# A three-layer cross-product tower on one core: how chunk 0's first outer products are fed, when the second half of w1 is loaded, and where x1 is split

## The edit

It does four things. (1) In the first half of chunk 0, nine of the 17 tiles (items 0 to 4) are still picked by TensorE; the other eight come from DRAM in two loads of four tiles. For that, the first half of `xg` is stored to the scratch as soon as it is gathered. (2) The second half of w1 is no longer loaded at the start, but issued by ScalarE after it has copied the first `xi`. (3) `WARM` goes from 36 to 54. (4) VectorE splits the second half of chunk 0's x1 at the start of batch 7, ahead of that batch's scaling and adding, and no longer behind them.

```diff
-FITEMS = 1 + (T0 - 1) // QT
+PICKED = 5
+FITEMS = PICKED + (T0 - 1 - QT * (PICKED - 1)) // HT
-WARM = 36
+WARM = 54
...
+def first_tiles(r):
+    return item_tiles(r) if r < PICKED else list(range(HT * (r - PICKED) + QT * (PICKED - 1), T0 - 1))[:HT]
...
             def load_xs(n, s, tiles, cols, ring):
-                if n >= FITEMS + ZRING:
+                if n >= PICKED + ZRING:
                     sp.wait_ge(z_ready, n - ZRING + 1)
...
+            sp.wait_ge(gathered[0][0], 16 * GATHERS // 2)
+            store_x0(0, 0, x0_first_stored[0])
+            sp.wait_ge(x0_first_stored[0], 32)
+            for r in range(PICKED, FITEMS):
+                load_xs(r, 0, first_tiles(r), half_cols(0), xs_half)
+
             sp.wait_ge(gathered[0][1], 16 * GATHERS // 2)
-            store_x0(0, 1, x0_first_stored)
-            sp.wait_ge(x0_first_stored, 32)
+            store_x0(0, 1, x0_first_stored[1])
+            sp.wait_ge(x0_first_stored[1], 32)
...
-            for half in range(2):
+
+            def load_w1(half):
                 fs = slice(half * FIELDS // 2, (half + 1) * FIELDS // 2)
                 act.dma_start(w1_raw[:, fs, :], w1[:, fs, :]).then_inc(w1_loaded[half], 16)
+
+            load_w1(0)
...
             act.wait_ge(xi_picked, 1)
             nc.scalar.activation(xi[:, 0, half_cols(0)], xi_ps, ACT.Copy).then_inc(xi_first_ready, 1)
+
+            load_w1(1)
             copy_first_x0t(0)
...
             for r in range(FITEMS):
-                make_first(r)
-                if r in (2, 4, 6):
-                    rest_of_w1(3 + r // 2 - 1)
-            for p in range(6, W1P):
+                if r < PICKED:
+                    make_first(r)
+                else:
+                    multiply(r, HT, xi[:, 0, half_cols(0)], xs_half, z_half)
+                if r in (2, 4):
+                    rest_of_w1(2 + r // 2)
+            for p in range(5, W1P):
                 rest_of_w1(p)
             split_x1(0, half_cols(0), 1, 0)
...
+                    if k == 0 and j == BATCHES // 2 - 1:
+                        split_x1(0, half_cols(1), 2, CB // 2)
                     dve.wait_ge(y_act, 3 * jj + 1)
                     dve.wait_ge(y_done, 4 * jj + 4)
...
-                    if k == 0 and j == 7:
-                        split_x1(0, half_cols(1), 2, CB // 2)
...
-            for r in range(FITEMS):
+            for r in range(PICKED):
                 pick(r)
...
-            for r in range(FITEMS - 2, FITEMS):
+            for r in range(PICKED - 2, FITEMS):
                 use_first(r)
```

More of the change, by code:

```diff
@@ L184, in cin_tower @@
         gathered = [[sem(f"gathered_{i}_{m}") for m in range(2)] for i in range(GC)]
-        x0_first_stored = sem("x0_first_stored")
+        x0_first_stored = [sem(f"x0_first_stored_{m}") for m in range(2)]
         xi_picked = sem("xi_picked")
@@ L302, in _ @@
                     if k == GC:
-                        pool.wait_ge(x0_first_stored, 32)
+                        pool.wait_ge(x0_first_stored[1], 32)
                     else:
@@ L462, in multiply @@
             def multiply(n, tiles, left, right, into):
-                dve.wait_ge(xs_loaded[n % ZRING], 16 * ((n - FITEMS) // ZRING + 1))
+                dve.wait_ge(xs_loaded[n % ZRING], 16 * ((n - PICKED) // ZRING + 1))
                 if n >= ZRING:
@@ L471, in make_first @@
             def make_first(r):
-                tiles = len(item_tiles(r))
+                tiles = len(first_tiles(r))
                 dve.wait_ge(picked, r + 1)
@@ L662, in use_first @@
             def use_first(r):
-                use_item(r, item_tiles(r), z_half, half_cols(0))
+                use_item(r, first_tiles(r), z_half, half_cols(0))
             pe.wait_ge(const_loaded, 16)
```

## The computation

```python
def cin(input, W0, b0, W1, b1, W2, b2):      # input (B, 64, 16)
    x_vec = input
    for W, b in ((W0, b0), (W1, b1), (W2, b2)):
        z = jnp.einsum('bhd,bfd->bhfd', x_vec, input)       # outer product over the fields
        x_vec = jnp.einsum('oc,bcd->bod', W, z.reshape(B, h * f, d)) + b[None, :, None]
        outs.append(x_vec.sum(axis=2))
    return jnp.concatenate(outs, axis=1)
e = jnp.stack([tbl_0[ids[:, 0]], ..., tbl_63[ids[:, 63]]], axis=1)
h = jnp.concatenate([cin(e, ...), dense_ctx], axis=1)
h = relu(h @ W_top1 + b_top1); h = relu(h @ W_top2 + b_top2); y = h @ W_top3
```

## Baseline

| | before |
|---|---|
| median of 3 runs (lowest to highest) | 1159.46 us (1158.97 to 1160.32) |
| the profiled execution: its own time; its span | 1164.96 us; 1163.1 us |
| busy in the span: PE, DVE, ACT, POOL | 1136.4 (98%), 944.0 (81%), 912.1 (78%), 420.6 (36%) us |
| granted TensorE clock, mean of the span | 0.987 |
| granted clock from 10 to 20, 20 to 24, 24 to 28 us | 0.86, 0.50, 0.57 |
| granted clock from 70 to 80 us | 0.83 |
| PE busy from 70 to 80 us | 6.45 us |
| DMA share and rate from 10 to 20 us | 0.96, 378 GB/s |
| the two loads of w1, 2048 KB each, issue to landing (median) | 16.7 us |
| a load of four half-width xs tiles, 512 KB, before 60 us (median) | 5.7 us |

### One profiled run, no edit

One profiled execution on the slowest core, in us unless ns is written; L12 is line 12 of the kernel. 1 busy time (PEld: TensorE's weight loads), 2 busy tenths in 40 slices (PEclk: granted clock), 3 DMA queues, 4 the chain that ended last, 5 costly groups with the idle time before them and its releaser, 6 DMA issues.

```text
span 1163.1 us, 15978 instructions
## 1 busy us (share of the span) xinstructions
PE 1136.4 (98%) x4646; PEld 812.2 (70%) x4646; DVE 944.0 (81%) x1730; ACT 912.1 (78%) x3208; POOL 420.6 (36%) x292
## 2 busy tenths in 40 slices
PE   6989999999999999999999999999999999999999
PEld 5865676676767767676767867676777867677636
DVE  3768889898996789989897698989898688989840
ACT  3565688888886789898987689888888688889931
POOL 6888887462716036280817018081000000000000
PEclk8999999999999999999999999999999999999979
DMA  6435333223334232322343332232233422121020
GB/s 247 108 78 149 92 107 95 73 80 99 103 94 132 93 88 76 105 77 83 81 123 95 128 89 88 76 93 73 87 109 104 146 69 88 58 65 37 1 109 1
DMA packets 55162, 107.57 MB, mean 92 GB/s; under 512 B 8577, under 2 KB 27777, under 8 KB 54178
## 3 DMA queue, kind: packets, MB, share of 16 engines
q1 hardware_dynamic: 38242, 83.05, 22.7%
q10 hardware_dynamic: 8640, 21.38, 5.3%
q0 software_dynamic: 8192, 2.11, 2.1%
HBM read 100.41 MB, written 6.10 MB: 92 GB/s over the span
## 4 chain that ended last, share of the span: by engine, by line
PE 79%; ACT 10%; issue 0%; DVE 0%; ACTq 0%
PE acc L612 18%; PE y_act_ps L707 12%; PE y_act_ps L709 12%; PE y_act_ps L708 12%; ACT batch_sb L394 9%; PE small_ps L649 5%; PE g_ps L635 5%; PE y_dve_ps L709 4%; PE y_dve_ps L707 4%; PE y_dve_ps L708 4%; PE small_ps L629 1%; PE y_act_ps L738 1%; ACT x1h L346 1%; PE y_act_ps L750 0%; PE y_dve_ps L738 0%
## 5 line engine op out<-in xcount | busy, mean ns | idle before, releaser
L394 ACT ACTIVATE batch_sb<-y_act_ps,x0t_sb 128x128 f32<-128x128 f32 x3072 | 823.6, 439 | 161.7 <-PE y_act_ps L709 160.1
L311 POOL DMA_INDIRECT xg<-in_table,rows_chunk x256 | 398.6, 1557 | 75.5 <-issue 73.3
L562 DVE SCALAR_TENSOR_TENSOR batch_sb<-y_dve_ps,x0t_sb,batch_sb 128x128 f32<-128x128 f32 x1024 | 287.2, 342 | 150.5 <-PE y_dve_ps L709 150.2
L707 PE MATMUL y_act_ps<-w1h,x1h 128*128 128x512 f32 x768 | 357.7, 466 | 8.0 <-DVE x1l L496 6.7
L709 PE MATMUL y_act_ps<-w1h,x1l 128*128 128x512 f32 x768 | 302.7, 394 | 0.0
L708 PE MATMUL y_act_ps<-w1l,x1h 128*128 128x512 f32 x768 | 301.8, 393 | 0.0
L612 PE MATMUL acc<-z,w_sb 128*128 128x512 f32 (+1 forms) x578 | 258.0, 568 | 2.9 <-DVE z L467 2.9
L584 DVE TENSOR_TENSOR acc<-acc,batch_sb 128x1536 f32<-128x1536 f32 x128 | 223.9, 1749 | 0.0
L707 PEld LDWEIGHTS y_act_ps<-w1h,x1h 128*128 128x128 f32 x768 | 145.1, 189 | 78.9 <-ACT batch_sb L394 24.5
L708 PEld LDWEIGHTS y_act_ps<-w1l,x1h 128*128 128x128 f32 x768 | 145.5, 189 | 50.4 <-issue 27.3
L709 PEld LDWEIGHTS y_act_ps<-w1h,x1l 128*128 128x128 f32 x768 | 144.9, 189 | 32.9
(11 more groups left out here) (71 smaller groups left out, 604.1 us busy)
## 6 DMA issues: line engine op xcount, KB each, us to landing
xs<-x_scratch SPq DMA_DIRECT2D x124, 512.0 KB, 3.4
w_sb<-in_w ACTq DMA_DIRECT2D x52, 256.0 KB, 3.6
x_scratch<-xg SPq DMA_DIRECT2D x62, 96.0 KB, 2.9
g_sb<-in_w ACTq DMA_DIRECT2D x2, 2048.0 KB, 16.7
xg<-in_table,rows_chunk POOLq DMA_INDIRECT x256, 3.0
xi<-x_scratch SPq DMA_DIRECT2D x15, 256.0 KB
xs<-x_scratch SPq DMA_DIRECT2D x15, 256.0 KB, 8.1
batch_sb<-in_w ACTq DMA_DIRECT2D x3, 1024.0 KB, 6.9
```

The source lines that it names most:

```text
L311: nc.gpsimd.indirect_dma_start(out=xg[:, s, j * DIM:(j + 1) * DIM], out_offset=None, in_=table, in_offset=bass.IndirectOffsetOnAxis(ap=row ...
L394: last = nc.scalar.activation(batch_sb[:, b, i, n * H:(n + 1) * H], y_act_ps[i][:, n * H:(n + 1) * H], ACT.Copy, scale=scale_of(k, q, f))
L562: last = nc.vector.scalar_tensor_tensor(out=slot, in0=y_dve_ps[j % 2][:, n * H:(n + 1) * H], scalar=scale_of(k, q, f), in1=slot, op0=ALU.m ...
L707: nc.tensor.matmul(unit_ps[:], x1h[:, k % 2, cols], high, start=True, stop=False)
```

## Timing with the edit

Change in run time: -0.66%.

| | before | after |
|---|---|---|
| median (lowest to highest) | 1159.22 us (1158.88 to 1160.32) | 1151.91 us (1150.18 to 1152.84) |
| ratio, 95% interval | | 0.9934, 0.9916 to 0.9951 |
| profiled execution: its time; its span | 1164.96 us; 1163.1 us | 1151.04 us; 1149.2 us |
| first matmul of layer 1 | 41.09 us | 37.93 us |
| first matmul of chunk 1's first item | 82.52 us | 74.23 us |

The change is worth 7.3 us by the times. The two profiled executions differ by 13.9 us, because that of before was a long one: 5.7 us over the median of its kernel. So the profiles are compared here by landmarks up to chunk 1's first item, where the changed code ends (82.52 against 74.23 us, 8.3 us earlier), and the rest is looked at by itself further down.

A forecast was written before the change was run, and what follows sets the result against it. The prediction took TensorE (98% busy from layer 1 on) as the bound. Start 4 us plus split 4.9 us made 8.9 us off 1159.5, so 1150.5 us, with 1147 to 1154 in 8 of 10 cases.

The forecast's parts named there:

- The split: Second half's entry into layer 1, chunk 0: TensorE's 3.55 us wait for x1l and slow stretch go, 5.2 us, net 4.9.
- The 0.3 us: VectorE's batch 7 still lies before the next item, so 0.3 us of the 5.2 us comes back.
- The start: Before layer 1 in chunk 0: layer 1 begins near 37 us in place of 41.1, 4 us earlier.
- the gathers: Kernel start: without w1's second half the first gathers land near 18 us, not 21.4, with TensorE still warm.
- w1's half: Second half of w1, 2.1 MB at some 378 GB/s plus latency, issued after the xi copy, lands near 27 us.
- The xi copy: Kernel start: held back by ScalarE's four roundings (3.9 us) to about 19.5 us, against 22.6.
- the two loaded items: VectorE makes them by 31.6 us after waiting for w1; TensorE, idle since about 25, needs near 5 us, not 3.8.
- The step that failed: Before layer 1: VectorE waits for w1's half at remainder 4, until near 29 us; no wait for loaded tiles was counted.
- The strongest way to the other side: Shared DMA engines: loads land 9 us later, layer 1 starts near 46, split's gain eaten, 1160 to 1162 us; slower 0.04.

## Review

### Why the prediction was right

The kernel became 7.3 us faster (0.9934, 0.9916 to 0.9951); 8.9 us had been forecast, 1150.5 us with a range from 1147 to 1154, against 1151.91 measured. The main cause is the early split of x1's second half: alone it made the kernel 3.9 us faster, and in the traces it takes 5.1 us out of the stretch between the start of layer 1 and chunk 1. The smaller part is the earlier start of layer 1, 3.2 us in the trace. Together they are 8.3 us by the landmarks of the two traces, 1.0 us more than by the times; where that 1.0 us went is open.

| profiled kernel | first matmul of layer 1 | chunk 1's first item | between |
|---|---|---|---|
| before | 41.09 | 82.52 | 41.43 |
| start changed only, two executions | 38.02; 40.15 | 79.38; 81.62 | 41.36; 41.47 |
| split moved only | 40.88 | 77.25 | 36.37 |
| after | 37.93 | 74.23 | 36.30 |
| after, with 36 idle matmuls | 38.14 | 74.47 | 36.33 |
| after, both halves of w1 at the start | 38.69 | 75.01 | 36.32 |
| after, all 17 tiles picked | 36.41 | 72.72 | 36.31 |

**The split: right, in mechanism and size.** The prediction said that TensorE's wait of 3.55 us for x1l and the slow stretch behind it would go, 5.2 us, of which 0.3 would come back, so 4.9. The last column shows it: 41.4 to 41.5 us in all three executions with the late split, 36.3 to 36.4 in all five with the early one, 5.1 us, whatever stands around it. With the split moved alone the kernel took 1154.49 against 1158.35 us, 3.9 us less (ratio 0.9965, 0.9948 to 0.9982). In the kernel before, ScalarE had made x1h by 69.72 us, and VectorE then waited 1.58 us for TensorE and worked 2.9 us at batch 7 before it came to x1l at 74.52:

```profile
69.24 0.48 ACT L341 ACTIVATE x1h<-acc,params_sb 128x256 fp32r<-128x256 f32 x1 [1.59 <-PE acc L612]
...
71.60 1.12 DVE L562 SCALAR_TENSOR_TENSOR batch_sb<-y_dve_ps,x0t_sb,batch_sb 128x128 f32<-128x128 f32 x4 [1.58 <-PE y_dve_ps L709]
...
72.84 1.75 DVE L584 TENSOR_TENSOR acc<-acc,batch_sb 128x1536 f32<-128x1536 f32 x1
```

So VectorE paid nothing for the early split: it works at the same pieces in another order, in time in which it had waited. The 0.3 us that the prediction gave back to VectorE's batch did not show. From the tenth matmul of the second half to chunk 1's first item it is 3.73 us in both kernels; what is missing from 5.2 us is that the nine matmuls before it take 2.33 us and not 2.1. That the sum of 4.9 us comes so close to 5.1 is in this small part luck.

**The start: right in direction, 0.8 us too large, and one wait was wrongly named.** Layer 1 was to begin near 37 us, 4 us earlier; it began at 37.93, 3.2 us earlier. Two of the steps held: the gathers landed at 17.9 us (near 18 was said), and w1's half at 26.2 (near 27). Two did not. The xi copy was at 20.55 us, not 19.5, since the four roundings began only when the first half of w1 had landed, at 16.75 us, no earlier than before (16.57; with their 3.9 us that alone gives 20.5). And the two loaded items were not made at 31.6 us behind a wait for w1, but at 34.1 us (32.85 plus 1.23) behind a wait for their own tiles. Of these 2.5 us only 0.9 us reached layer 1: TensorE had begun the first of the two items at 31.30 us and was at it, mostly at half clock, until the second was ready. Both took it 5.54 us, where near 5 were said, and its idle time before them began at 27.7 us, not at about 25. The step that failed is the one that let the store and the loads run freely beside w1's half. The DMA table of the kernel after, from 17 to 28 us (packets, MB, share of 16 engines), shows what it missed:

```profile
q10 hardware_dynamic: 144, 2.10, 50.3%
q1 hardware_dynamic: 479, 0.26, 8.4%
```

q10 is ScalarE's queue with w1's half, 2.10 MB in 144 packets, near 15 KB each; q1 is SyncE's with the store, 416 packets of some 0.5 KB, and the first 63 of the loads behind it. From the issue of the store to the issue of those loads 8.7 us passed; with both halves of w1 loaded at the start it was 3.3 us. The store is two transfers of 96 KB. The 208 packets of the first were moved by 20.5 us; those of the second, issued at the same time as w1's half, waited: none moved from 20.5 to 22.5 us, and from 23 to 25 us the two queues moved nearly packet for packet:

```profile
q10 hardware_dynamic: 46, 0.75, 87.9%
q1 hardware_dynamic: 45, 0.02, 3.8%
```

The last 154 packets of the store moved from 25 to 26 us, when w1's half was nearly in. The Trainium skill, "DMA: Bandwidth & Descriptors", section "Queues, rings and completion order", says that each DMA engine takes turns between its queues packet by packet. The traces agree with it from 23 us on, if the packets of the table are the page's: 45 small packets against 46 large ones. The 2 us before that, in which q1 moved nothing, the turns do not explain. That the turns are what delays the store, and not another limit in memory, was not tried by itself.

**What each piece of the start is worth.** With both halves of w1 at the start, layer 1 began 0.8 us later than in the kernel after; with 36 idle matmuls (`WARM`) in place of 54, 0.2 us later. Neither is shown to be more than chance, since two executions with the same start differ by 2.1 us there, and the ratios, 0.9936 and 0.9939 against 0.9934, do not tell them apart. With all 17 tiles picked layer 1 began at 36.41 us, 1.5 us earlier, and the kernel took 1149.29 us, ratio 0.9922 (0.9898 to 0.9946). That is earlier than in each of the four executions that load eight tiles beside the late half of w1 (37.93 to 40.15 us), so by the traces the loaded tiles cost rather than gained; the times alone do not settle it. While they are under way TensorE idles 3.6 us and falls to half clock, where picking them keeps it busy at full clock. The start change without the split gave ratios of 1.0 (0.998 to 1.0019) and 0.9978 (0.9958 to 0.9998) in two timings; on top of the early split it moved the ratio from 0.9965 to 0.9934. How much of the 3.2 us of the trace it brings in the time is left open, from nothing to about 4 us. Without the loaded tiles it is clear: with the early split and all 17 tiles picked, w1's half late and 54 idle matmuls in place of 36 moved the start of layer 1 from 40.88 to 36.41 us and the time from 1154.49 to 1149.29 us. So this part of the change is what brings the start forward. How much of it is the late half of w1 and how much the idle matmuls was not tried apart.

**The end: same work, different clock.** From chunk 1's first item to the end nothing was changed, yet that stretch took from 1074.8 to 1081.1 us in the profiled executions. From the last matmul of layer 1 to the end it was 53.9 us in the kernel before, 49.5 in the kernel after and 47.9 with all 17 tiles picked, so most of it lies there. The windows 52 to 30 us before the end of the span show the granted clock (from and to, length, PE busy and matmuls, granted clock, DMA share, GB/s). The kernel before:

```profile
1111.10:1133.10 22.00, 20.86 (x37) 0.69 0.37 144
```

The kernel after:

```profile
1097.20:1119.20 22.00, 20.47 (x50) 0.92 0.37 144
```

And the kernel with all 17 tiles picked:

```profile
1095.50:1117.50 22.00, 20.48 (x57) 1.00 0.37 144
```

In the kernel before, the clock fell while TensorE was busy without a gap (0.72 from 1112 to 1114 us, 0.50 from 1114), and before the loads of this stretch, issued from 1113.78 us, moved anything (DMA share 0.00 from 1112 to 1114), so they did not bring it down. Another 1.3 us lies behind TensorE's 2.1 us wait at chunk 1's entry into layer 1: from 110 to 130 us the granted clock was 0.91 in the kernel before and 1.00 in the kernel after. These two stretches, 4.3 and 1.3 us, and the 8.3 us of the landmarks make up the 13.9 us between the two profiles. The same kernel varies like this from run to run: all tiles picked took 1149.25 us at a mean granted clock of 0.999 and 1154.57 us at 0.993. No part of the change is credited with it. The strongest way to the other side that the prediction named, loads landing 9 us late and the split's gain eaten, did not come; the delay of the loads is of that kind, but was 2.5 us at the second loaded item and 0.9 us at layer 1.

### What to carry to other kernels

Look for the short operation that TensorE waits for, and what its engine does ahead of it: here 0.5 us of VectorE work stood behind a wait and 2.9 us of work that TensorE did not wait for. Moving it was worth 5.1 us in the traces and 3.9 us in the time, since the half clock behind the wait went too. Be wary of a small store that others wait for beside a large load on another queue: here it took 8.7 us in place of 3.3 until the loads behind it were issued. Look at the bytes per packet of both queues in that window. Replacing engine work by loads at a point where the engine would otherwise idle saves nothing, and can cost the clock: TensorE idled 3.6 us here and then worked at a granted clock of 0.57.

### What the runs showed of the hardware

- 192 KB stored in packets of 0.5 KB, the second half of it beside a 2.1 MB load of about 15 KB packets: 8.7 us from the issue of the store to the issue of the loads that follow it; without the large load 3.3 us. From 23 to 25 us the queues moved 45 and 46 packets.
- A DMA that stands behind an ACTIVATE in ScalarE's code was issued before that ACTIVATE ran: w1's second half at 18.63 us, the xi copy ahead of it at 20.55 us.
- TensorE's granted clock fell in the closing stretch in some executions, in the kernel before without a gap in its work and before the loads there moved anything. From the last matmul of layer 1 to the end it took 47.9 us where the clock was 1.00, 49.4 to 49.5 at 0.92, and 53.9 at 0.69 (mean of the same 22 us). What decides it was not settled.
- When work came back after an idle stretch, the clock could still be full and fall later. After 3.74 us without work it was 1.00 for 0.7 us (four matmuls in 0.68 us), then 0.58 from 19 to 22.5 us. After 3.64 us it was 1.00 for 0.7 us, then 0.57 from 32 to 36. After 4.72 us it was 0.50 from the first matmul (four in 1.19 us).
